# A rebuilt front of a deformable-attention kernel: q in 32x32 tiles, a convolution on two engines, one score product per phase

## The chip, the cores and the metric

The kernel runs on one core of a Trainium2 chip. The core has a matrix engine (TensorE, PE in the rows), three engines for elementwise work (VectorE, DVE; ScalarE, ACT; GpSimd, POOL), a queue engine that issues transfers (SyncE, SP), an on-chip memory of 128 partitions (SBUF) and a smaller one that TensorE writes (PSUM, `ps`, eight banks of 512 numbers a partition). The metric is device time in microseconds (us) of one execution.

## The reference, cut to what matters

Two images of 256 channels, 32x32 pixels, go through three layers: a convolutional block with deformable attention, a linear attention over the 2048 tokens, and 16 experts. The change concerns the first layer alone:

```python
xn = _bn(x, bn1_g, bn1_b)                       # scale and shift a channel
q = _gconv1x1(xn, qw)                           # 8 groups, each 32 channels -> 32
off = conv(q.reshape(16, 32, 32, 32), off_dw_w, stride 4, pad 1)   # one 6x6 filter a channel
off = jax.nn.gelu(off + off_dw_b, approximate=False)
off = jnp.tanh(jnp.einsum('bchw,oc->bohw', off, off_pw_w)) * 4.0   # 2 offsets at 8x8 points
kv = _grid_sample(xn.reshape(16, 32, 32, 32), grid + off)          # bilinear, 64 points a group
k, v = _gconv1x1(kv, kw), _gconv1x1(kv, vw)
pos = grid_q - grid_kv                          # 1024 x 64 pairs of offsets, 16 times
bias = sign(pos) * log1p(abs(pos))              # then a 2 -> 64 -> 64 -> 1 network per pair
attn = softmax(q k^T / sqrt(32) + bias); out = attn v
```

Everything is in float32.

## The kernel before, in words

The program is written by hand, engine by engine: each engine runs its own list in order, and semaphores hold it where it needs another's result. There is no scheduler. What sets the order is the order of the lines in each engine's block and the `wait_ge` lines between them. The program is cut into blocks; a block ends for all engines together.

**The front (first block)** goes from the loads to k and v. SyncE issues the loads in one row: the small columns `cols`, both halves of the image `x_cm` (128 channels each), the weights, the constants, and a second copy of the image by tokens, `x_tm`. VectorE makes `xn` (L407) once both halves are there, and `diag_w`, 36 diagonal matrices that hold the filter (L411). GpSimd clears the padded image `qpad` and later scales the token copy `xt` (L282, L285). TensorE makes q for 128 channels at a time with a block-diagonal weight (L295); ScalarE and VectorE copy it into `qpad` (L354, L423). The convolution is 36 products on TensorE, one for each filter position, accumulated in one bank (L303); each reads `qpad` at every fourth row and column. ScalarE applies GELU (L357), TensorE the pointwise product (L314), ScalarE tanh (L362), and VectorE turns the result into pixel positions in four steps (L428 twice, L432, L434).

Bilinear sampling is a product with hat functions, max(0, 1 - |pixel - position|): for each of 8 token tiles `kt`, ScalarE computes a distance (Abs, L372) and the hat of it (Relu, L378), VectorE multiplies the x hat with the y hat (L439), and TensorE multiplies the image's tokens with it (L325). There are two buffers for the product, so VectorE waits for TensorE two steps back. Between these steps the log offsets are made: the positions go through a small buffer in DRAM to another layout, VectorE subtracts (L442), ScalarE takes Abs, Sign and Ln (L382 to L385), VectorE multiplies (L447), SyncE writes the result to DRAM and reads back two tables of 64 copies each, `tab[0]` and `tab[1]` (L225). Last come the copies of the sampled tokens (L453, L455), k and v (L332, L337), their scaling into `kz` (L468) and the copies of v into `vaug` (L393).

**The main loop (second block)** has 16 phases, one for each group and image, of 32 steps. GpSimd scales the phase's table by the network's first weights (L627). In a step VectorE adds a row and a column of the table (`first`, L717), VectorE or ScalarE, in turn, applies ReLU (L726, L751), TensorE runs the second layer in 64x64 tiles (`second`, L663), ScalarE applies bias and ReLU out of PSUM (L766), and TensorE adds the third layer into the score bank in 128x32 tiles (`third`, L674). Once a phase TensorE adds q k^T to that bank (`scores`, L685), after ScalarE has copied the bank's old content (`keep`, L544); the softmax of the phase before is worked in between (L495 to L538). The half of the keys that a pixel row belongs to is told apart by laying k twice into `kz_now`, with zeros in the other half's place, which GpSimd does in each phase (L639); the score is therefore two products of 128 rows and 512 columns. There are four buffers for the first layer and four for the second, so each engine can run only a few steps ahead of the next.

The blocks behind it (output projection and MLP, linear attention and routing, experts) start when the loop ends.

## Time and profile before

| | |
|---|---|
| median of 3 runs | 1335.4 us (1335.36 to 1336.13) |
| the profiled execution, its own time | 1332.64 us |
| its span from the first to the last instruction | 1330.8 us |
| TensorE busy | 1203.0 us (90%) |
| VectorE busy | 1061.3 us (80%) |
| ScalarE busy | 964.4 us (72%) |
| GpSimd busy | 198.0 us (15%) |

Busy time is an average over very different stages, so the front and the loop are read apart. In a timeline a row gives the start, the length, the engine, the line, what is written from what, how many instructions are merged, and in brackets how long the engine had stood idle and whose end released it. `front_arena` is the front's and the loop's scratch memory, `t_tm` holds `xn` first and the tables later. A float32 product appears as two instructions, called passes here, each with its own weight load (PEld, not shown).

### The profile page before, as it was taken

What the parts mean: (1) busy time and instruction counts of PE and PEld (TensorE: products, weight loads), DVE (VectorE), ACT (ScalarE), POOL (GpSimd) and SP (SyncE); (2) the same over time, 40 slices, a digit from 0 to 9 for tenths busy, and PEclk for the clock granted to TensorE, in tenths of its full rate; (3) what the DMA queues carried; (4) which work ended last, traced back from release to release, by engine and by line L of the source; (5) the groups of instructions that cost most, each with busy time, mean ns of one, the idle gap of its engine ahead of it and who ended that gap; (6) DMA issues with size and microseconds to landing.
All of it is one profiled execution on the core that took longest, in us unless ns stands there. A gap on an engine that the chain in (4) does not pass through costs nothing. (4 is left out here: it accounts for less than half of the span.)

```text
span 1330.8 us, 22358 instructions
## 1 busy us (share of the span) xinstructions
PE 1203.0 (90%) x8893; PEld 500.6 (38%) x8893; DVE 1061.3 (80%) x1411; ACT 964.4 (72%) x1120; POOL 198.0 (15%) x144
## 2 busy tenths in 40 slices
PE   6756999999999999999999999999899979996592
PEld 2442222222222222222222222222488868774351
DVE  3147999999999999999999999999645559895322
ACT  1165999999999999999999999999745524444011
POOL 5102022021021030130220220100000110022104
PEclk9976999999999999999999999999999989997695
DMA  4015011011011011010010110300000010020124
GB/s 189 1 40 198 9 24 33 1 33 33 1 33 33 2 33 33 1 33 23 11 33 1 33 33 1 108 1 1 1 1 1 1 64 2 1 81 24 62 95 131
DMA packets 20965, 47.83 MB, mean 36 GB/s; under 512 B 3144, under 2 KB 8092, under 8 KB 19839
## 3 DMA queue, kind: packets, MB, share of 16 engines
q1 hardware_dynamic: 19328, 42.69, 10.5%
q0 software_dynamic: 1536, 3.72, 0.9%
q8 instruction: 72, 1.18, 0.4%
q14 instruction: 29, 0.24, 0.1%
HBM read 37.40 MB, written 9.48 MB: 35 GB/s over the span
## 5 line engine op out<-in xcount | busy, mean ns | idle before, releaser
L717 DVE TENSOR_TENSOR front_arena<-t_tm 128x1024 f32<-128x1024 f32 x514 | 625.7, 1256 | 30.3 <-PE ps L663 26.0
L766 ACT ACTIVATE front_arena<-ps,cols_sb 128x1024 f32<-128x1024 f32 x512 | 554.9, 1121 | 45.1 <-PE ps L663 45.1
L663 PE MATMUL ps<-front_arena,pbw_sb 64*64 64x512 f32 x4096 | 507.6, 606 | 14.4 <-DVE front_arena L726 10.5
L751 ACT ACTIVATE front_arena<-front_arena 128x1024 f32<-128x1024 f32 x257 | 273.4, 1064 | 7.5 <-DVE front_arena L717 7.5
L674 PE MATMUL ps<-front_arena,pbw_sb 128*32 128x512 f32 x2056 | 274.7, 606 | 0.9 <-ACT front_arena L766 0.9
L663 PEld LDWEIGHTS ps<-front_arena,pbw_sb 64*64 64x64 f32 x4096 | 129.5, 132 | 380.9 <-issue 190.6
L627 POOL TENSOR_SCALAR t_tm<-t_tm,cols_sb 128x1024 f32<-128x1024 f32 x32 | 90.2, 2826 | 607.3 <-DMA t_tm<-log_offsets 607.2
L726 DVE TENSOR_SCALAR front_arena<-front_arena 128x1024 f32<-128x1024 f32 x256 | 175.4, 685 | 0.0
L674 PEld LDWEIGHTS ps<-front_arena,pbw_sb 128*32 128x32 f32 x2056 | 40.5, 108 | 165.3 <-ACT front_arena L766 100.8
L1678 ACT ACTIVATE tail_arena<-ps 128x306 f32<-128x306 f32 x16 | 6.8, 426 | 52.6 <-PE ps L1697 52.6
L991 DVE TENSOR_TENSOR hid_lo<-mlp_arena,hid_hi 128x512 fp32r<-128x512 f32 x32 | 22.1, 692 | 25.9 <-ACT hid_hi L935 25.9
L1131 POOL TENSOR_TENSOR t_tm<-t_tm,rows_sb 128x1024 f32<-128x1024 f32 x4 | 9.6, 2391 | 221.2 <-DVE attn_tm L167 221.2
L882 PE MATMUL ps<-mlp_lo,hid_hi 128*128 128x256 f32 x128 | 38.1, 298 | 0.0
L1753 DVE TENSOR_TENSOR tail_arena<-ps,attn_tm 128x256 f32<-128x256 f32 (+1 forms) x32 | 11.9, 414 | 32.4 <-PE ps L1708 32.4
L883 PE MATMUL ps<-mlp_hi,hid_hi 128*128 128x256 f32 x128 | 36.7, 287 | 0.0
L884 PE MATMUL ps<-mlp_hi,hid_lo 128*128 128x256 f32 x128 | 36.6, 286 | 0.0
L303 PE MATMUL ps<-front_arena 128*128 128x256 f32 x72 | 33.3, 639 | 2.5 <-DVE front_arena L423 2.5
L1396 ACT ACTIVATE tail_arena<-ps 128x256 f32<-128x256 f32 x16 | 6.1, 382 | 40.5 <-PE ps L1209 40.5
L325 PE MATMUL ps<-front_arena,attn_tm 128*128 128x256 f32 x64 | 17.8, 447 | 19.1 <-DVE front_arena L439 19.1
L428 DVE SCALAR_TENSOR_TENSOR front_arena<-front_arena,consts_sb 128x1024 f32<-128x1024 f32 x2 | 2.5, 1226 | 38.6 <-ACT front_arena L362 38.6
L685 PE MATMUL ps<-front_arena 128*128 128x512 f32 x64 | 31.8, 619 | 1.5 <-ACT soft L544 1.5
L930 ACT ACTIVATE mlp_arena<-ps,cols_sb 128x512 f32<-128x512 f32 x32 | 22.0, 687 | 13.1 <-PE ps L859 12.1
(218 smaller groups left out, 1359.4 us busy)
## 6 DMA issues: line engine op xcount, KB each, us to landing
t_tm<-log_offsets SPq DMA_DIRECT2D x64, 256.0 KB, 4.7
x_cm<-in_x_cm SPq DMA_DIRECT2D x2, 1024.0 KB, 6.4
attn_tm<-in_x_tm SPq DMA_DIRECT2D x1, 2048.0 KB, 14.4
mlp_w_sb<-in_mlp_t SPq DMA_DIRECT2D x2, 1024.0 KB, 6.6
ew_a_sb<-in_ew_t SPq DMA_DIRECT2D x1, 2048.0 KB, 13.5
expert_in<-front_arena SPq DMA_DIRECT2D x4, 512.0 KB
mlp_w_sb<-in_ew_t SPq DMA_DIRECT2D x1, 2048.0 KB, 7.3
attn_tm<-in_expert_b SPq DMA_DIRECT2D x1, 2048.0 KB, 7.0
```

The costliest lines, as they stand in the source:

```text
L303: last = pe.matmul(ps[:, 0, 0:CT * NB * J], diag_w[:, k], qpad[:, :, ky:ky + DS * (JW - 1) + 1:DS, kx:kx + DS * (JW - 1) + 1:DS], start=k ...
L627: nc.gpsimd.tensor_scalar(t, t, cols[:, C_W1 + co:C_W1 + co + 1], pb1 if co else 0.0, ALU.mult, ALU.add).then_inc(tab_ready, 1)
L663: last = pe.matmul(ps[i * HID:(i + 1) * HID, bank(s) + j, :], w2[r], h1[r, i * IB:(i + 1) * IB], start=True, stop=True)
L674: last = pe.matmul(ps[n * DH:(n + 1) * DH, SIM, :], strip[:, JU - 1 - u:JU - 1 - u + DH], h2[:, t % H2_RING, j], start=False, stop=t >= JF ...
L685: last = pe.matmul(ps[:, SIM, :], kz_now[:, i].rearrange("p g i u -> p (g i u)"), q[:, i * (W // NI):(i + 1) * (W // NI)], start=i == 0, s ...
L717: nc.vector.tensor_tensor(z1[:, s % Z_RING], tab[b][0][:, f, :].unsqueeze(1).to_broadcast([P, W, W]), tab[b][1][:, f, :].unsqueeze(2).to_b ...
L726: nc.vector.tensor_scalar(z, z, 0.0, None, ALU.max).then_inc(h1_ready_v, 1)
L751: nc.scalar.activation(z, z, ACT.Relu).then_inc(h1_ready_a, 1)
L766: nc.scalar.activation(h2[:, s % H2_RING].rearrange("p j n -> p (j n)"), ps[:, bank(s):bank(s) + 2, :].rearrange("p a n -> p (a n)"), ACT. ...
L882: pe.matmul(y, hid_hi[:, m, tok], mlp2_lo[:, m], start=False, stop=False, skip_group_check=True)
L883: pe.matmul(y, hid_hi[:, m, tok], mlp2_hi[:, m], start=False, stop=False, skip_group_check=True)
L884: last = pe.matmul(y, hid_lo[:, m, tok], mlp2_hi[:, m], start=False, stop=m == MT - 1, skip_group_check=True)
```

## The change

In the front, q is computed with 32x32 weights, one per group, into four column tiles of the array: the four combinations of image and upper or lower image half. So a PSUM bank holds one group, and its 128 partitions hold image, half and channel; `qpad` keeps rows by their place modulo 4. Rows that the other half's filter needs come from 32 more small products (`q_edge`). The filter's last row, 6 positions, stays on TensorE; VectorE computes the other 30 as multiply-add steps into two accumulators in turn. The token copy of the image is no longer loaded and scaled by GpSimd, but made by 32 transposes on TensorE, which ScalarE copies. SyncE loads smaller weights, and each image half has its own semaphore. ScalarE loads its GELU table at the start. The pointwise product uses four row tiles; the constants of the pixel positions are folded, so that one VectorE step per coordinate is left. In the hats, VectorE does `min(d, 1) - 1` for five of the eight token tiles and for x, and ScalarE keeps Relu for tiles 1, 4 and 6; there are three distance buffers. Log offsets are laid out on 128 partitions instead of 64. Sampling is done in 128x32 tiles into one bank, k in 32x64 tiles with image on the partitions, and `kz` is written once with the zeros in place. The first table is scaled inside the front, one half by VectorE and one by ScalarE.

In the loop, GpSimd starts with the second table, `kz_now` and its copies are gone, and the score is one product of 64 rows per phase.

```diff
+HQ = IB // W
+Q_PHASE = HQ // DS + 1
+PE_TAPS = 6
+ACT_HATS = (1, 4, 6)
...
+            def tap(k):
+                ky, kx = divmod(k, KS)
+                y0 = (ky - 1) % DS * Q_PHASE + (ky - 1) // DS
+                return qpad[:, y0:y0 + JG, :, kx:kx + DS * (JW - 1) + 1:DS].rearrange("p y g x -> p (y g) x")
...
+                sp.dma_start(qkv_w, a["qkv_w"]).then_inc(ld_w, 16)
+                sp.dma_start(x_cm[:, 0], a["x_cm"][:, 0]).then_inc(ld_x[0], 16)
+                sp.dma_start(consts[:, 0:P], a["consts"][:, 0:P]).then_inc(ld_ident, 16)
+                sp.dma_start(x_cm[:, 1], a["x_cm"][:, 1]).then_inc(ld_x[1], 16)
+                sp.dma_start(consts[:, P:], a["consts"][:, P:]).then_inc(ld_rest, 16)
...
-                nc.gpsimd.memset(qpad, 0.0).then_inc(cleared, 1)
...
-                    for n in range(NB * NI):
-                        pe.matmul(ps[:, ct * NB * NI + n, :], qkv_w["q"][:, ct],
-                                  xn[:, ct, n * IB:(n + 1) * IB], start=True, stop=True).then_inc(q_done, 1)
+                    for gl in range(GL):
+                        r = slice(gl * DH, (gl + 1) * DH)
+                        for b in range(NB):
+                            for i in range(NI):
+                                n = b * NI + i
+                                last = pe.matmul(ps[n * DH:(n + 1) * DH, ct * GL + gl, :], wq[r, ct],
+                                                 xn[r, ct, half(b, i, IB)], start=True, stop=True)
+                        last.then_inc(q_done, 1)
...
+                                n = b * NI + i
+                                at = b * HW + (HQ - i) * W
+                                last = pe.matmul(ps[n * DH:(n + 1) * DH, gl, ct * W:(ct + 1) * W], wq[r, ct],
+                                                 xn[r, ct, at:at + W], start=True, stop=True)
...
+                            last = pe.transpose(ps[:, 4 + n % 4, (i * CT + ct) * P:(i * CT + ct + 1) * P],
+                                                xn[:, ct, at:at + P], ident)
+                    last.then_inc(xt_turned, 1)
...
-                for k in range(KS * KS):
-                    ky, kx = divmod(k, KS)
-                    last = pe.matmul(
-                        ps[:, 0, 0:CT * NB * J], diag_w[:, k],
-                        qpad[:, :, ky:ky + DS * (JW - 1) + 1:DS, kx:kx + DS * (JW - 1) + 1:DS],
-                        start=k == 0, stop=k == KS * KS - 1)
+                pe.wait_ge(edge_kept, NB * NI)
+                for k in range(PE_TAPS):
+                    last = pe.matmul(ps[:, 0, 0:G * JG * JW], diag_w[:, k], tap(KS * KS - PE_TAPS + k),
+                                     start=k == 0, stop=k == PE_TAPS - 1)
...
-                        last = pe.matmul(ps[:, cb, 0:GL * J], xt[:, b * KT + kt, ct * P:(ct + 1) * P],
-                                         w[:, ct, :, b, :], start=kt == 0, stop=kt == KT - 1)
+                        for gl in range(GL):
+                            c0 = ct * P + gl * DH
+                            last = pe.matmul(ps[gl * DH:(gl + 1) * DH, 1, cb * J:(cb + 1) * J],
+                                             xt[:, b * KT + kt, c0:c0 + DH], w[:, ct, gl, b, :],
+                                             start=kt == 0 and cb == 0, stop=kt == KT - 1, skip_group_check=True)
...
+                nc.scalar.activation(warm_f, cols[:, C_PB3:C_PB3 + 1], ACT.Gelu)
...
+                for kt in range(KT):
+                    if kt >= 3:
+                        act.wait_ge(hat_ready, kt - 2)
+                    nc.scalar.activation(dist[:, kt % 3], pix[:, 1], ACT.Abs,
+                                         bias=neg_px[:, kt + 1:kt + 2]).then_inc(dist_ready, 1)
+                    if kt - 1 in ACT_HATS:
+                        hat_act(kt - 1)
...
+                act.wait_ge(u_loaded[0], 16 * 2 * JS)
+                nc.scalar.activation(tab[0][1], tab[0][1], ACT.Identity, scale=cols[:, C_W1 + 1:C_W1 + 2], bias=pb1)
+                act.wait_ge(samp_done, KT)
+                act.wait_ge(kv_ready, 1)
+                nc.scalar.activation(twice(1), kv.rearrange("p c (g u) -> p c g u", g=JG), ACT.Copy).then_inc(twice_a, 1)
...
+                taps = [*range(KS, KS * KS - PE_TAPS), *range(KS)]
+                for n, k in enumerate(taps):
+                    w = cols[:, C_DWW + k:C_DWW + k + 1]
+                    if k == 0:
+                        dve.wait_ge(edge_kept, NB * NI)
+                    if n < 2:
+                        nc.vector.tensor_scalar(acc[:, n], tap(k), w, None, ALU.mult).then_inc(tap_done, 1)
+                    else:
+                        dve.wait_ge(tap_done, n - 1)
+                        nc.vector.scalar_tensor_tensor(acc[:, n % 2], tap(k), w, acc[:, n % 2], ALU.mult, ALU.add
...
+                dve.wait_ge(conv_done, 1)
+                nc.vector.tensor_tensor(acc[:, 0].rearrange("p n x -> p (n x)"),
+                                        acc[:, 0].rearrange("p n x -> p (n x)"), ps[:, 0, 0:G * JG * JW],
+                                        ALU.add).then_inc(conv_ready, 1)
...
+                def hat_vector(src):
+
+                    n_v[0] += 1
+                    nc.vector.tensor_scalar(src, src, 1.0, 1.0, ALU.min, ALU.subtract).then_inc(hat_v, 1)
...
+                    if kt not in ACT_HATS:
+                        dve.wait_ge(dist_ready, kt + 2)
+                        hat_vector(d)
+                    dve.wait_ge(hat_v, n_v[0])
+                    if kt >= 2:
+                        dve.wait_ge(samp_done, kt - 1)
+                    if kt in ACT_HATS:
+                        dve.wait_ge(hat_a, ACT_HATS.index(kt) + 1)
+                        nc.vector.scalar_tensor_tensor(hat[:, kt % 2], d, -1.0, wx, ALU.mult, ALU.mult
+                                                       ).then_inc(hat_ready, 1)
+                    else:
+                        nc.vector.tensor_tensor(hat[:, kt % 2], wx, d, ALU.mult).then_inc(hat_ready, 1)
...
+                    if kt == U_AFTER + 1:
+                        dve.wait_ge(mag_ready, 1)
+                        nc.vector.tensor_tensor(pos, mag, sgn, ALU.mult).then_inc(u_ready, 1)
...
+                nc.vector.tensor_copy(twice(0), sampled).then_inc(kv_ready, 1)
+                dve.wait_ge(u_loaded[0], 16 * 2 * JS)
+                nc.vector.tensor_scalar(tab[0][0], tab[0][0], cols[:, C_W1:C_W1 + 1], None, ALU.mult)
...
-                nc.gpsimd.memset(kz_now, 0.0).then_inc(kz_ready, 1)
-                pool.wait_ge(kz_ready, 1)
                 for g in range(G):
                     for b in range(NB):
-                        pool.wait_ge(u_loaded[b], g * (32 * JS) + 32 * JS)
-                        table(b)
-                        pool.wait_ge(kz_free, g * 2 + (b + 1))
-                        for i in range(NI):
-                            nc.gpsimd.tensor_copy(
-                                kz_now[:, i, :, i, :],
-                                kz[:, g * 2 + b].rearrange("p (g u) -> p g u", g=JG)
-                            ).then_inc(kz_ready, 1)
+                        if g + b >= 1:
+                            pool.wait_ge(u_loaded[b], g * (32 * JS) + 32 * JS)
+                            table(b)
 
             @block.tensor
...
-                    pe.wait_ge(kz_ready, p * NI + 3)
-                    q = qpad[:, p // (NB * GL) * NB + p % NB, 1:1 + W, 1:1 + W]
-                    for i in range(NI):
-                        last = pe.matmul(ps[:, SIM, :], kz_now[:, i].rearrange("p g i u -> p (g i u)"),
-                                         q[:, i * (W // NI):(i + 1) * (W // NI)],
-                                         start=i == 0, stop=False, skip_group_check=True)
-                    last.then_inc(kz_free, 1)
+                    g, b = divmod(p, NB)
+                    r = slice(b * HID, (b + 1) * HID)
+                    pe.matmul(ps[:, SIM, :], kz[r, g].rearrange("p g i u -> p (g i u)"),
+                              q_rows(r, g), start=True, stop=False, skip_group_check=True)
 
...
-                            if k == 0:
-                                dve.wait_ge(tab_ready, g * 4 + 2 * (b + 1))
+                            if k == 0 and p >= 1:
+                                dve.wait_ge(tab_ready, 2 * p)
```

The following rows are instructions of an engine in program order, equal ones in a row merged, with the line, what is written from what, and the shape; after the change the lines are those of the changed file. First TensorE in the front before: q (L295), convolution (L303), pointwise product (L314), sampling (L325), k and v.

```order
L295 MATMUL ps<-t_tm,front_arena 128x512 x8
L303 MATMUL ps<-front_arena 128x256 x36
L314 MATMUL ps<-front_arena 128x128 x16
L325 MATMUL ps<-front_arena,attn_tm 128x256 x32
L332 MATMUL ps<-front_arena 128x128 x2
L337 MATMUL ps<-front_arena 128x128 x4
L228 UNCONDITIONAL_BRANCH
```

And now: q (L319), edge rows (L332), transposes (L345), convolution (L352), pointwise product (L362), sampling (L373), k (L384), v (L390).

```order
L319 MATMUL ps<-t_tm,front_arena 32x512 x32
L332 MATMUL ps<-t_tm,front_arena 32x32 x32
L345 MATMUL ps<-consts_sb,t_tm 128x128 x32
L352 MATMUL ps<-front_arena 128x256 x6
L362 MATMUL ps<-front_arena 128x256 x8
L373 MATMUL ps<-front_arena,attn_tm 32x64 x128
L384 MATMUL ps<-front_arena 64x64 x16
L390 MATMUL ps<-front_arena 128x128 x4
```

The convolution shrinks from 36 products to 6; edge rows and transposes are new ahead of it; sampling has four times as many products, of a quarter of the columns.

TensorE at the first score before, between the second layer (L663) and the third (L674):

```order
L674 MATMUL ps<-front_arena,pbw_sb 32x512 x4
L663 MATMUL ps<-front_arena,pbw_sb 64x512 x8
L685 MATMUL ps<-front_arena 128x512 x2
L674 MATMUL ps<-front_arena,pbw_sb 32x512 x4
L663 MATMUL ps<-front_arena,pbw_sb 64x512 x8
L674 MATMUL ps<-front_arena,pbw_sb 32x512 x4
```

And now (second layer L747, score L768, third layer L758):

```order
L747 MATMUL ps<-front_arena,pbw_sb 64x512 x8
L758 MATMUL ps<-front_arena,pbw_sb 32x512 x4
L747 MATMUL ps<-front_arena,pbw_sb 64x512 x8
L768 MATMUL ps<-front_arena 128x512
L758 MATMUL ps<-front_arena,pbw_sb 32x512 x4
L747 MATMUL ps<-front_arena,pbw_sb 64x512 x8
```

Of the two products at this place one is left; nothing else moves.

VectorE in the front before, from the normalized image (L407) to the first hat products (L439):

```order
L407 TENSOR_SCALAR t_tm<-x_cm,s_col,cols_sb 128x2048 x2
L411 TENSOR_TENSOR front_arena<-consts_sb,cols_sb 128x4608
L418 TENSOR_SCALAR front_arena<-rows_sb 128x256
L419 COPY front_arena<-rows_sb 128x256
L423 COPY front_arena<-ps 128x16x32 x4
L428 SCALAR_TENSOR_TENSOR front_arena<-front_arena,consts_sb 128x1024 x2
L432 TENSOR_SCALAR front_arena<-front_arena 128x2048
L434 TENSOR_SCALAR front_arena<-front_arena 128x2048
L439 TENSOR_TENSOR front_arena<-front_arena 128x1024 x5
```

And now, with the taps at L495 and L498, the positions at L515, the hats at L524 and their products at L541 and L538:

```order
L473 TENSOR_SCALAR t_tm<-x_cm,s_col,cols_sb 128x2048
L479 TENSOR_TENSOR front_arena<-consts_sb,cols_sb 128x768
L473 TENSOR_SCALAR t_tm<-x_cm,s_col,cols_sb 128x2048
L485 COPY front_arena<-ps 128x4x4x32 x3
L495 TENSOR_SCALAR front_arena<-front_arena,cols_sb 128x256 x2
L498 SCALAR_TENSOR_TENSOR front_arena<-front_arena,cols_sb 128x256 x28
L501 TENSOR_TENSOR front_arena<-front_arena 128x256
L503 TENSOR_TENSOR front_arena<-front_arena,ps 128x256
L510 COPY soft<-consts_sb 128x17 x2
L515 SCALAR_TENSOR_TENSOR front_arena<-front_arena,consts_sb 128x1024 x2
L524 TENSOR_SCALAR front_arena<-front_arena 128x1024 x2
L541 TENSOR_TENSOR front_arena<-front_arena 128x1024
```

Thirty taps and two sums stand between q's copies and the positions, and the hats' first half has come over from ScalarE.

## Rows read from the trace of the kernel before

**Rows 1.** Stages: stretch, length, busy us (and count) by engine, PEclk, DMA share, GB/s.

```profile
22.00:56.00 34.00, 33.30 (x72) 15.60 (x72) 0.14 (x1) 0.39 (x1) 15.64 (x2) 0.95 0.00 0
...
115.00:946.00 831.00, 824.67 (x6552) 219.73 (x6552) 795.98 (x863) 784.18 (x802) 109.84 (x59) 1.00 0.10 25
```

**Rows 2.** Timeline of the first 115 us.

```profile
9.16 2.60 DVE L407 TENSOR_SCALAR t_tm<-x_cm,s_col,cols_sb 128x2048 f32<-128x2048 f32 x2 [4.44 <-DMA x_cm<-in_x_cm]
...
10.65 9.13 PE L295 MATMUL ps<-t_tm,front_arena 128*128 128x512 f32 x16 [10.65 <-DVE t_tm L407]
...
12.49 0.34 PEld L295 LDWEIGHTS ps<-t_tm,front_arena 128*128 128x128 f32 x1 [0.52 <-issue]
...
13.35 0.34 PEld L295 LDWEIGHTS ps<-t_tm,front_arena 128*128 128x128 f32 x1 [0.52 <-issue]
...
22.28 33.30 PE L303 MATMUL ps<-front_arena 128*128 128x256 f32 x72 [2.50 <-DVE front_arena L423]
...
55.62 0.47 ACT L357 ACTIVATE front_arena<-ps,cols_sb 128x256 f32<-128x256 f32 x1 [34.76 <-PE ps L303]
...
64.49 1.23 DVE L434 TENSOR_SCALAR front_arena<-front_arena 128x2048 f32<-128x2048 f32 x1
...
72.41 10.73 PE L325 MATMUL ps<-front_arena,attn_tm 128*128 128x256 f32 x40 [12.37 <-DVE front_arena L439]
...
84.20 1.28 ACT L385 ACT_TABLE_LOAD   x1
...
89.71 1.21 DVE L447 TENSOR_TENSOR t_tm<-t_tm 64x1024 f32<-64x1024 f32 x1
...
93.98 5.17 SPq L225 DMA_DIRECT2D t_tm<-log_offsets  x8
96.99 0.41 DVE L453 COPY front_arena<-ps 32x256 f32<-32x256 f32 x1 [2.16 <-PE ps L325]
...
104.54 2.17 ACT L393 ACTIVATE soft<-ps,consts_sb 128x128 f32<-128x128 f32 x8 [12.93 <-PE ps L337]
...
111.06 3.16 DVE L717 TENSOR_TENSOR front_arena<-t_tm 128x1024 f32<-128x1024 f32 x2 [1.16 <-issue]
```

**Rows 3.** Groups by line, first 145 us: count, busy us, mean ns, idle before.

```profile
L439 DVE TENSOR_TENSOR front_arena<-front_arena 128x1024 f32<-128x1024 f32 x8 | 9.8, 1223 | 17.1 <-ACT front_arena L378 12.6 <-PE ps L325 4.5
...
L378 ACT ACTIVATE front_arena<-front_arena 128x1024 f32<-128x1024 f32 x9 | 9.3, 1040 | 0.0
L372 ACT ACTIVATE front_arena<-front_arena,consts_sb 128x1024 f32<-128x1024 f32 x8 | 9.2, 1144 | 0.2
```

**Rows 4.** Timeline of the loop around one score.

```profile
431.27 1.95 PE L663 MATMUL ps<-front_arena,pbw_sb 64*64 64x512 f32 x16
...
433.17 1.99 PE L685 MATMUL ps<-front_arena 128*128 128x512 f32 x4
...
435.09 1.07 PE L674 MATMUL ps<-front_arena,pbw_sb 128*32 128x512 f32 x8
...
437.25 2.36 DVE L717 TENSOR_TENSOR front_arena<-t_tm 128x1024 f32<-128x1024 f32 x2 [0.41 <-PE ps L663]
437.25 1.11 ACT L766 ACTIVATE front_arena<-ps,cols_sb 128x1024 f32<-128x1024 f32 x1 [1.18 <-PE ps L663]
```

**Rows 5.** The score's line: duration ns min/median/max, first and last start.

```profile
L685 PE MATMUL ps<-front_arena x64: 592/593/697, 122.4 to 898.5; 128*128 128x512 f32 x64
```

**Rows 6.** Timeline of TensorE in the linear attention: small tiles and transposes.

```profile
1114.71 0.73 PE L1242 MATMUL ps<-tail_arena 32*128 32x128 f32 x16
1115.37 0.71 PE L1253 MATMUL ps<-tail_arena 128*128 128x128 f32 x4
```

**Rows 7.** Timeline of VectorE: multiply-add with a per-partition factor.

```profile
1246.67 6.42 DVE L1744 SCALAR_TENSOR_TENSOR t_tm<-tail_arena,x_cm,t_tm 128x256 f32<-128x256 f32 x16
```

**Rows 8.** Groups of the page: ScalarE copies of 256 elements out of PSUM.

```profile
L1396 ACT ACTIVATE tail_arena<-ps 128x256 f32<-128x256 f32 x16 | 6.1, 382 | 40.5 <-PE ps L1209 40.5
```

**Rows 9.** Transfers of the page: KB each, us to landing.

```profile
t_tm<-log_offsets SPq DMA_DIRECT2D x64, 256.0 KB, 4.7
```

401 lines of the change are left out of this document (203 added, 198 removed).

## The prediction

> **What bounds the kernel now.** I read the stages first [rows 1], then the timeline of the first 115 us [rows 2], then one phase of the main loop. There are three: the front up to 107 us, the main loop, of which [rows 1] has 115 to 946 us with TensorE busy for 824.67 of 831, and the MLP, attention and experts behind it, which the change leaves as they are. In the front no engine is the bound throughout: the work is one chain. It waits for the image (VectorE starts at 9.16), runs q on TensorE (10.65 to 19.8), convolves on TensorE for 33.30 us, goes through ScalarE from 55.62, reaches the pixel positions at 65.72, ends sampling just before 96.99, and ends at 106.71 with the last copy of v [rows 2]. While TensorE convolves, VectorE and ScalarE are busy for 0.14 and 0.39 us of 34 [rows 1]: this is where the front can be shortened.
>
> In the loop, one phase takes (898.5 - 122.4) / 15 = 51.7 us [rows 5]. In [rows 4] TensorE goes from one group to the next without a hole: 16 passes of the second layer in 1.90 us, the score in 1.92 (433.17 to 435.09), the third layer in 1.07. After the score ScalarE stands idle for 1.18 us and VectorE for 0.41 us, both waiting for TensorE. So TensorE sets the phase there, and a shorter score shortens the phase as long as it takes away no more than those 1.18 us.
>
> **The change, part by part.** Times are those of the profiled execution (span 1330.8, its own time 1332.6 us; the median of the runs is 2.8 above that).
>
> *Image and q.* Both halves of the image (2 MB) are there at 9.16, and VectorE then needs 1.30 us a half [rows 2]. After the change the first half is waited for alone, with 1.23 MB issued up to it. By bytes alone that is 1.23/2.03 x 9.16 = 5.6 us; without any gain it is 9.16; I take 6.6, nearer the first, since the queue is the same. The first half is normalized at 7.9 and q starts at 8.0 (was 10.65). Each product is two passes (8 matmuls are 16 passes in [rows 2]); q is now 64 passes of 512 columns in 32x32 tiles, in groups of four column tiles. No row shows 32x32 tiles. The nearest is the second layer: 64x64 tiles, four at a time, 1.90 us for 16 passes [rows 4], so 0.95 us for a group of 8. In [rows 2] the weight loads of the early q passes are 0.86 us apart (12.49 and 13.35); five such and eleven of (9.13 - 5 x 0.86) / 11 = 0.44 make up the 9.13 us: the passes start at the lower of TensorE's two clock levels, 1.2 GHz, and go on at 2.4. So a group costs 2 x 0.86 = 1.72 early on. Four groups at 2 x 1.72 + 2 x 0.95 = 5.3 end at 13.3, four more at 17.1, and VectorE has copied the last bank at 18.0. Bounds: all sixteen tiles side by side, paced like [rows 6] (16 passes in 0.66 us, 0.041 each) and held only by the second image half: 13.2; one pass behind the other at 0.44: 36.
>
> *Convolution.* 36 products of 256 columns cost 72 passes, 33.30 / 72 = 0.46 us each; sampling's 256-column passes cost 10.73 / 40 = 0.27 [rows 2]. The difference is the moving operand, which the convolution reads at every fourth element. Now VectorE does 30 taps of 256 elements and TensorE 6. The same VectorE instruction with a per-partition factor, unit stride, takes 6.42 / 16 = 0.40 us [rows 7]: 12.0 us, so 18.0 to 30.0, and 0.5 for the sum. TensorE has in that time 64 short passes for the edge rows (0.045: 3 us, to 20.1), 32 transposes (0.71 / 4 = 0.18: 5.7, to 26), whose copies ScalarE does beside them, and 12 passes at 0.46, to 31.6. With 0.7 for the hand-over and the last sum the GELU starts at 32.3 instead of 55.62: -23.3. VectorE's 30 taps have 1.1 us of slack against TensorE.
>
> At this place the Trainium skill speaks against the change. The row shows 0.46 against 0.27 us for the same 256 columns [rows 2]. The Trainium skill, Advanced Engine Details and Errata, section SBUF Cachelines, says that SBUF is read in 16-byte lines and that an access pattern which takes a new line at every access pays a penalty; the convolution's rows agree with it. By that rule VectorE's taps, which step 16 bytes, would pay as well. What that would cost is worked out below, among the rivals.
>
> *GELU to pixel positions.* Was 55.62 to 65.72: 10.1 us. Now GELU 0.5, the first tile of the pointwise product 0.9, eight tanh copies of 256 elements at 0.30 to 0.38 [rows 8] (2.7), and one VectorE step of 1.25 instead of four (two more cancel into constants, the other half runs beside tanh): 5.35, so 37.65. -4.75. The GELU table, loaded at the start, is off this path.
>
> *Hats and sampling.* Was 65.72 to 96.99: 31.3 us, paced by ScalarE, which did both Abs (1.14) and Relu (1.04) of each step [rows 3]. Now Relu is VectorE's in five of eight steps, as a step with constants (1.23 us for 2048 elements at L434 in [rows 2], so 0.62 to 0.69 for 1024); products stay 1.22 [rows 3]. I stepped both engines through their waits: the offsets' position at +6.2, logarithm ready at +9.3 (ScalarE waits 1.9 for the position; behind it stand Abs 3 and the 1.28 us table load [rows 2]), VectorE waits from +8.1 to +10.4 for Abs 3, u ready at +13.0, last product at +20.05. Sampling's 32 passes a step at 0.041 are 1.3 us, hidden under VectorE's 1.8; the last one and the hand-over add 1.7. Sum 21.7: 59.35. -9.6.
>
> *Tail of the front.* Was 96.99 to 106.71: 9.7. The table of log offsets used to be loaded well before the loop asked for it; now ScalarE and VectorE scale the first table inside the front, so its load is on the path. Before, u was ready at 90.92 and its loads were issued from 93.98 [rows 2]: 3.06. After: u at 50.65, loads from 53.7, four of them issued in 2.6, the last landed 4.7 later [rows 9]: 61.0. Behind ScalarE's wait stand its scaling (1.1), half of the doubled kv (0.4), v's 8 passes (1.4) and the copies of v (4 x 0.38): 65.6, against 106.71: -41.1 in all so far. Sampling done at 59.35 is hidden by that load.
>
> *Start of the loop.* GpSimd no longer holds the first table: VectorE's 1.16 us of waiting at 111.06 [rows 2] goes: -1.1.
>
> *Score.* One product of 64 rows for two of 128: 2 passes instead of 4, 1.92 / 2 = 0.96 us less a phase [rows 4], 16 phases: -15.4. What is late next: ScalarE, which keeps 1.18 - 0.96 = 0.22 us of its idle time. VectorE's 0.41 is less than 0.96, so it falls 0.55 behind; it is let off two copies of kz by GpSimd beside it, and in [rows 4] TensorE never waits for it.
>
> Sum: -41.1 - 1.1 - 15.4 = -57.6. 1332.6 - 57.6 = 1275.0, and with the 2.8 to the median 1277.8: I predict 1278.
>
> **Rivals.**
> 1. *Row groups overlap too.* The sixteen tiles run side by side and q ends at 13.2 instead of 17.1: 1274. For it: passes of four row tiles in [rows 6] start 0.041 us apart. Against: no row has more than four tiles at once.
> 2. *Strided taps.* VectorE pays for the stride what TensorE pays, 0.46 - 0.27 = 0.19 us a tap: 30 x 0.59 = 17.8, VectorE ends at 36.7 with its sums and TensorE is no longer the later: +4.5, 1282. For it: the convolution's passes. Against: at 1.22 us for 1024 elements [rows 3] VectorE takes 1.2 ns for each, TensorE at unit stride 0.44 / 512 = 0.86, so VectorE has more time for a line. This is what the rule of the Trainium skill named above would make of the taps.
> 3. *The score's gain goes into another wait.* The score waits for ScalarE's copy of the last scores, and 0.96 us would be spent there: 15 us less gain, 1293. For it: ScalarE has only 0.22 us left. Against: it stood idle after each score, so it is not the late one.
> 4. *Slower than before: the 32-row tiles run one pass behind the other, and a sixteenth of the array at work leaves the clock at its lower level in q.* Then q costs 64 x 0.86 = 55.0 instead of 9.1 (+45.9), 96 passes of edges and k cost 0.71 / 4 = 0.18 each [rows 6] instead of 0.045 (+13), and sampling 256 x 0.18 = 46 instead of hiding under 20 (+26): +85, 1363. It decides where the three together pass 57.6 us. Against: the 0.041 us of the row tiles in [rows 6]. For it: no row shows this shape.
>
> **How the numbers follow.** Forecast 0.45, rival 1 0.2, rival 2 0.2, rival 3 0.1, rival 4 0.03, the rest 0.02. The image's bounds (-1.0 to +2.6) and half a microsecond a wait over some ten hand-overs stand on top of each. Rivals 1 and 2 lie at 1274 and 1282; with the bounds of the image and rival 3 the range is 1265 to 1296. A run of this kernel can be told from no change at about 0.2% (2.7 us), and only rival 4 does not reach that far: faster 0.96, same 0.01, slower 0.03.
>
> **What would show it.** In the profile after: q's passes end near 17 (13 for rival 1, over 30 for rival 4); taps 0.40 us apart (0.59 for rival 2); the GELU near 32; last copy of v near 66, behind the table's load and not behind sampling; two score passes a phase, the third layer 0.96 us behind their start, and phases of 50.8 us. If the phases stay at 51.7 the loop's step is wrong; if the front ends over 75, the tiles are.

## The result, and the profile after

The changed kernel takes 1277.3 us (median of 4 runs, 1276.3 to 1281.1) against 1335.4: a ratio of 0.9569, interval 0.9557 to 0.9582. The forecast was 1278. The number is right, but two of the steps behind it were wrong by about the same amount in opposite directions, and that they cancelled is luck. The profiled execution took 1277.9 us, its span 1276.1; the forecast for it was 1275.0.

First the timeline of the front after the change, which answers [rows 2].

```profile
8.71 2.02 PE L319 MATMUL ps<-t_tm,front_arena 32*32 32x512 f32 x32 [8.71 <-DVE t_tm L473]
...
11.21 2.02 PE L319 MATMUL ps<-t_tm,front_arena 32*32 32x512 f32 x32 [0.48 <-DVE t_tm L473]
...
13.39 1.29 DVE L485 COPY front_arena<-ps 128x512 f32<-128x512 f32 x2 [1.64 <-PE ps L319]
...
14.83 5.04 PE L345 MATMUL ps<-consts_sb,t_tm 128*128 128x128 f32 x32 [0.72 <-DVE front_arena L485]
15.51 16.42 DVE L498 SCALAR_TENSOR_TENSOR front_arena<-front_arena,cols_sb 128x256 f32<-128x256 f32 x28
...
19.71 5.68 PE L352 MATMUL ps<-front_arena 128*128 128x256 f32 x12
...
32.88 0.51 ACT L415 ACTIVATE front_arena<-front_arena,cols_sb 128x256 f32<-128x256 f32 x1 [12.17 <-DVE front_arena L503]
...
33.53 0.81 PE L362 MATMUL ps<-front_arena 32*128 32x256 f32 x4 [8.15 <-ACT front_arena L415]
```

q is done at 13.2, in two short bursts, and the second burst is held only by the second image half. Then VectorE convolves without a hole until 31.9, and TensorE, which has its 12 convolution passes done at 25.4, waits 8.15 us for the GELU. So VectorE is the later of the two by 6.5 us. The tail of the front and the start of the loop:

```profile
50.56 0.68 DVE L549 TENSOR_TENSOR front_arena<-front_arena 128x512 f32<-128x512 f32 x1
...
54.23 5.30 SPq L231 DMA_DIRECT2D t_tm<-log_offsets  x8
...
57.17 1.23 DVE L541 TENSOR_TENSOR front_arena<-front_arena 128x1024 f32<-128x1024 f32 x1
...
61.78 1.24 ACT L451 ACTIVATE t_tm<-t_tm,cols_sb 128x1024 f32<-128x1024 f32 x1 [6.61 <-DMA t_tm<-log_offsets]
...
63.47 2.05 PE L390 MATMUL ps<-front_arena 128*128 128x128 f32 x8 [2.66 <-ACT front_arena L454]
65.56 1.57 ACT L458 ACTIVATE soft<-ps,consts_sb 128x256 f32<-128x256 f32 x4 [2.23 <-PE ps L390]
67.38 0.95 POOL L722 MEMSET front_arena<- 128x1024 f32 x1 [65.56 <-POOLq L234]
...
70.15 2.29 DVE L798 TENSOR_TENSOR front_arena<-t_tm 128x1024 f32<-128x1024 f32 x2
```

ScalarE stands 6.61 us before the table of log offsets lands at 61.78, and v queues behind it: doubling, passes, copies, to 67.13. L722 is the first instruction behind the front's block, so its start marks the block's end.

One score in the loop after the change, which answers [rows 4], and the score's line with its least, median and longest duration and its first and last start, which answers [rows 5]:

```profile
385.06 1.95 PE L747 MATMUL ps<-front_arena,pbw_sb 64*64 64x512 f32 x16
...
386.96 1.14 PE L768 MATMUL ps<-front_arena 64*128 64x512 f32 x2
...
388.03 1.07 PE L758 MATMUL ps<-front_arena,pbw_sb 128*32 128x512 f32 x8
...
390.19 1.12 ACT L847 ACTIVATE front_arena<-ps,cols_sb 128x1024 f32<-128x1024 f32 x1 [0.33 <-PE ps L747]
```

```profile
L768 PE MATMUL ps<-front_arena x32: 597/650/706, 81.2 to 843.8; 64*128 64x512 f32 x32
```

From the second layer's start to the third layer's there are 2.97 us (388.03 - 385.06) where there were 3.82 in [rows 4]; ScalarE's idle time behind the score is 0.33 instead of 1.18, VectorE's is gone. Loop and tail are best cut at TensorE's first pass of the loop and ScalarE's last copy of the score bank, here before and then after:

```profile
114.97 3.69 PE L663 MATMUL ps<-front_arena,pbw_sb 64*64 64x512 f32 x16 [10.53 <-DVE front_arena L726]
...
946.33 0.69 ACT L544 ACTIVATE soft<-ps,cols_sb 128x512 f32<-128x512 f32 x1 [1.46 <-PEq L554]
```

```profile
74.04 3.69 PE L747 MATMUL ps<-front_arena,pbw_sb 64*64 64x512 f32 x16 [8.52 <-DVE front_arena L807]
...
891.66 0.69 ACT L636 ACTIVATE soft<-ps,cols_sb 128x512 f32<-128x512 f32 x1 [1.45 <-PEq L646]
```

| stretch | forecast | measured |
|---|---|---|
| front, to the last copy of v | -41.1 (65.6) | -39.6 (106.71 to 67.13) |
| from there to the loop's first pass | -1.1 | -1.4 (8.26 to 6.91) |
| loop, to the last score copy | -15.4 | -13.7 (831.36 to 817.62) |
| blocks behind the loop | 0 | 0.0 (384.47 to 384.44) |
| span | -57.6 | -54.7 |

### The profile page after: what moved, and what is told of

Read it like the earlier page. It is cut to its first block and busy times, and to the rows that moved or that the text cites. A ratio compares the mean times of both kernels' runs of the same rounds, so it can differ in the third digit from the quotient of the medians.

```text
span 1276.1 us, 22841 instructions
## 1 busy us (share of the span) xinstructions
PE 1151.4 (90%) x9149; PEld 473.0 (37%) x9149; DVE 1067.4 (84%) x1431; ACT 962.8 (75%) x1129; POOL 150.4 (12%) x108
## 5 line engine op out<-in xcount | busy, mean ns | idle before, releaser
L847 ACT ACTIVATE front_arena<-ps,cols_sb 128x1024 f32<-128x1024 f32 x512 | 555.0, 1121 | 32.4 <-PE ps L747 32.3
L747 PE MATMUL ps<-front_arena,pbw_sb 64*64 64x512 f32 x4096 | 507.6, 606 | 12.4 <-DVE front_arena L807 8.5
L758 PE MATMUL ps<-front_arena,pbw_sb 128*32 128x512 f32 x2056 | 274.5, 606 | 0.9 <-ACT front_arena L847 0.9
L747 PEld LDWEIGHTS ps<-front_arena,pbw_sb 64*64 64x64 f32 x4096 | 129.6, 132 | 378.6 <-issue 201.6
L758 PEld LDWEIGHTS ps<-front_arena,pbw_sb 128*32 128x32 f32 x2056 | 40.5, 108 | 165.6 <-ACT front_arena L847 113.3
L935 PE MATMUL ps<-xn_hi,z_lo 128*128 128x512 f32 x64 | 26.3, 411 | 2.8 <-ACT xn_hi L1003 1.6
L1578 DVE RECIPROCAL tail_arena<-tail_arena 128x256 f32<-128x256 f32 x16 | 27.9, 1743 | 0.0
L1807 PE MATMUL ps<-consts_sb,tail_arena 128*128 128x128 f32 x32 | 7.8, 425 | 22.2 <-DVE tail_arena L1840 22.2
L1079 DVE TENSOR_TENSOR t_tm<-ps,rows_sb 128x256 f32<-128x256 f32 x16 | 6.8, 423 | 24.6 <-PE ps L965 24.6
```

The source lines that it names most:

```text
L747: last = pe.matmul(ps[i * HID:(i + 1) * HID, bank(s) + j, :], w2[r], h1[r, i * IB:(i + 1) * IB], start=True, stop=True)
L758: last = pe.matmul(ps[n * DH:(n + 1) * DH, SIM, :], strip[:, JU - 1 - u:JU - 1 - u + DH], h2[:, t % H2_RING, j], start=False, stop=t >= JF ...
L847: nc.scalar.activation(h2[:, s % H2_RING].rearrange("p j n -> p (j n)"), ps[:, bank(s):bank(s) + 2, :].rearrange("p a n -> p (a n)"), ACT. ...
L1578: link(nc.vector.reciprocal(rk[:, t % 2], rk[:, t % 2]))
```

## The experiments

Each starts from the changed kernel unless said otherwise. Marks of the front and loop are read from the trace: the GELU's start, the block's end, the start of the first pass of the first score, and the start of the last pass of the last one. As the second experiment shows, whole times scatter by 4 us for a reason that lies behind the loop.

**Does q run sixteen tiles at once?**

```diff
-  ..., wq[r, ct], xn[r, ct, half(b, i, IB)], start=True, stop=True)
+  ..., wq[0:DH, ct], xn[0:DH, ct, half(b, i, IB)], start=True, stop=True)
```

> All four groups of an image half take the first 32 rows (weights and channels of the first group), so q is that of other channels; the passes are as many and as long. Theory (tiles in different row groups run side by side, sixteen at once): now only the four column tiles can overlap, 32 passes of a half are 8 rows of four. At the low pace of 0.86 us that is 6.9, at the high one of 0.43 it is 3.5; with the low pace first, about 5.3 and then 3.5. q ends near 17.6 instead of 13.2, GELU starts near 37 (35 to 42) instead of 32.9, the time is 1282 (1280 to 1287). Rival (the order of issue or the column tiles alone set the pace, rows do not matter): both bursts stay at 2.02 us, GELU at 32.9, the time at 1277 within 2.

The time is 1289.2 us (ratio 0.9658, 0.9641 to 0.9674). The timeline:

```profile
12.25 0.62 ACT L401 ACTIVATE front_arena<-ps 128x512 f32<-128x512 f32 x1 [1.02 <-PE ps L319]
13.95 0.62 ACT L401 ACTIVATE front_arena<-ps 128x512 f32<-128x512 f32 x1 [1.09 <-PE ps L319]
...
41.37 0.51 ACT L415 ACTIVATE front_arena<-front_arena,cols_sb 128x256 f32<-128x256 f32 x1 [11.02 <-DVE front_arena L503]
```

Copies now come 1.70 us apart, one for each bank of four column tiles with two passes each: 0.85 us a pass, and no overlap across banks. q ends at 22.4 instead of 13.2, and the GELU starts 8.5 us later. So different row groups do run side by side; with that taken away, q is four at a time as the forecast had it. The theory's size was short (q ends 9.2 us later instead of 4.4), because it let the pace rise to 0.43 us within the first burst, and in q it never rose. Whether 0.85 is TensorE's pace or that of small tiles is left to the last experiment.

**How much of a time is the change's?** The changed kernel once more.

> The changed kernel once more, as the measure for the runs beside it. Theory (what differs between executions of one kernel lies in the blocks behind the loop, where TensorE's granted clock dips at another moment each time): GELU at 32.9, first score at 81.2, last at 843.8, each within 0.4, and from the last score copy to the end anything from 383 to 388 us. Rival (the front and the loop vary as well): these marks move by more than 1 us.

The time is 1280.5 us (ratio 0.9573, 0.9559 to 0.9588). GELU 32.6, first score 81.0, last 843.6: all within 0.3 of the first profile; the block ends at 66.9, 0.5 earlier. But the tail behind the last score copy has 387.9 us (span 1279.4 minus 891.48) instead of 384.4. A table of stretches (PE, PEld, DVE, ACT, POOL busy, then the granted clock), first of the changed kernel, then of its repeat, shows the first place where they part:

```profile
1016.66:1041.66 25.00, 16.98 (x110) 14.05 (x110) 14.91 (x34) 7.59 (x20) 4.92 (x6) 0.93 0.22 85
```

```profile
1016.00:1041.00 25.00, 17.79 (x103) 14.76 (x101) 12.45 (x31) 7.32 (x19) 4.64 (x6) 0.80 0.23 85
```

TensorE is idle for about a third of this stretch, behind the MLP, and is granted 0.93 on average in the first execution and 0.80 in the second, with the same program. Until then the two run alike; here the repeat falls 2.4 us behind, loses 3.5 more between 240 and 280 us behind the last score copy, and wins back 2.3 later. The profiles of all these experiments but one (392) have tails between 383.2 and 388.0 us, whatever was changed in the front. The clock of this stretch goes with them: in the 25 us that start 125 us behind the last score copy it is 0.93 in each profile with a tail up to 384.5, before and after the change, 0.80 to 0.85 in those from 386.7 to 388.0, and 0.69 in the one of 392. No run set this clock by itself, so that it is the cause is argued and not shown. A gain of 2 us in the front is therefore read from its marks and not from the time.

**What does a tap pay for?** The filter reads neighbouring pixels.

```diff
-  qpad[:, y0:y0 + JG, :, kx:kx + DS * (JW - 1) + 1:DS]
+  qpad[:, y0:y0 + JG, :, kx:kx + JW]
```

> The filter's positions read neighbouring pixels instead of every fourth one, so the convolution's values are others; counts and sizes stay. Theory (the step of 16 bytes is what a tap pays for): VectorE's 28 taps fall from 0.586 to 0.40 us each and end near 26.7 instead of 31.9, TensorE's 12 passes fall from 0.47 to 0.27 and end near 23; GELU starts near 27.7, 5.2 earlier, and the time is 1272. Rival (each tap waits for the one before it or two before it on the same accumulator, and that wait sets the pace): taps stay at 0.58 to 0.59, GELU at 32.9, the time at 1277 within 2; only TensorE's passes get shorter.

```profile
15.20 11.17 DVE L498 SCALAR_TENSOR_TENSOR front_arena<-front_arena,cols_sb 128x256 f32<-128x256 f32 x28
19.96 2.97 PE L352 MATMUL ps<-front_arena 128*128 128x256 f32 x12
...
27.32 0.51 ACT L415 ACTIVATE front_arena<-front_arena,cols_sb 128x256 f32<-128x256 f32 x1 [6.37 <-DVE front_arena L503]
```

A tap takes 11.17 / 28 = 0.399 us instead of 16.42 / 28 = 0.586, a pass 0.25 instead of 0.47, and the GELU starts 5.6 us earlier. The rival (the wait between taps on one accumulator) falls. The last score starts 6.0 us earlier too (837.8); the time is 1275.4 and not 1272, because this execution's tail has 387.6 us.

**Can TensorE take more of the filter?**

```diff
-PE_TAPS = 6
+PE_TAPS = 11
```

> TensorE takes 11 of the 36 filter positions, VectorE 25. Theory (VectorE's taps alone decide when the GELU starts, TensorE is done 6.5 us before them): VectorE loses five taps of 0.586, 2.9 us, and ends near 29.0; TensorE gains ten passes of 0.473 and ends near 30.1; the larger diagonal weights take VectorE 0.8 us more, of which 0.4 delays the second image half. GELU starts near 31.4, 1.5 earlier, the time is 1276 (1275 to 1277). Rival (strided reads of both engines get in each other's way, so that TensorE's further passes slow VectorE's taps or are slowed): GELU not before 32.5, the time at 1277 or above.

```profile
14.74 6.54 PE L345 MATMUL ps<-consts_sb,t_tm 128*128 128x128 f32 x32 [0.73 <-DVE front_arena L485]
15.44 13.57 DVE L498 SCALAR_TENSOR_TENSOR front_arena<-front_arena,cols_sb 128x256 f32<-128x256 f32 x23
21.12 10.27 PE L352 MATMUL ps<-front_arena 128*128 128x256 f32 x22
...
31.49 0.42 DVE L503 TENSOR_TENSOR front_arena<-front_arena,ps 128x256 f32<-128x256 f32 x1 [2.03 <-PE ps L352]
```

GELU at 31.95, 0.9 earlier; the time, 1278.9, tells nothing. Taps take 13.57 / 23 = 0.59 and passes 0.47 as before, beside each other for 8 us, so the rival's contention is not there. The GELU's start lies between the theory's 31.4 and the rival's 32.5. The balance tipped instead: the transposes took 6.54 us in this execution (5.04 in the first), and VectorE's last sum waits 2.03 us for TensorE. Nine positions, tried in a combination below, do better: the GELU starts at 31.0 to 31.2 there.

**Is the score on TensorE's path?** The score product is issued a second time.

```diff
+                    pe.matmul(ps[:, SIM, :], kz[r, g].rearrange("p g i u -> p (g i u)"),
+                              q_rows(r, g), start=False, stop=False, skip_group_check=True)
```

> The score product is issued twice into the same bank, so q k counts double; everything else stays. Theory (the score's passes stand on TensorE's path in the loop): two more passes take 0.9 to 1.0 us a phase, the phase goes from 50.84 to 51.7 or 51.8, and the time to 1291 to 1293, as far above as the loop was shortened. Rival (the loop got shorter because GpSimd no longer copies the keys and scales the first table, and the score hides behind ScalarE's wait): the phase stays under 51.1, the time under 1282.

```profile
443.79 1.14 PE L768 MATMUL ps<-front_arena 64*128 64x512 f32 x2 [0.19 <-ACT soft L636]
...
444.78 1.04 PE L770 MATMUL ps<-front_arena 64*128 64x512 f32 x2
...
445.74 1.06 PE L758 MATMUL ps<-front_arena,pbw_sb 128*32 128x512 f32 x8
```

The second product takes 0.96 us (445.74 - 444.78), the last score starts at 857.1 instead of 843.8, and the time is 1292.9 (ratio 0.9691, 0.9672 to 0.9710). Two passes more in each phase put the last score 13.3 us back (the first only 0.2), about the 13.7 that two passes fewer had given. That GpSimd's copies of the keys are gone is not where the loop's gain came from.

**What holds v in the tail?** ScalarE doubles the sampled tokens before it waits for the table, not behind it.

```diff
-                act.wait_ge(u_loaded[0], 16 * 2 * JS)
-                nc.scalar.activation(tab[0][1], tab[0][1], ACT.Identity, ...
...
                 nc.scalar.activation(twice(1), kv.rearrange("p c (g u) -> p c g u", g=JG), ...
+                act.wait_ge(u_loaded[0], 16 * 2 * JS)
+                nc.scalar.activation(tab[0][1], tab[0][1], ACT.Identity, ...
```

> ScalarE doubles the sampled tokens for v before it waits for the first table of log offsets; nothing else differs. Theory (in the front's tail v stands behind the table only because of ScalarE's order): doubling at 60.0 instead of 62.9, v's passes done by 62.6, the copies of v directly behind the table's scaling, 63.0 to 64.6; block end 64.9 instead of 67.4, first score 78.7 instead of 81.2, 2.5 us less in front and loop together. Rival (the table or the keys decide when the block ends): block end at 66.9 or later, first score within 0.5 of 81.2.

```profile
60.73 2.08 PE L390 MATMUL ps<-front_arena 128*128 128x128 f32 x8
...
62.91 1.55 ACT L458 ACTIVATE soft<-ps,consts_sb 128x256 f32<-128x256 f32 x4
64.72 0.95 POOL L722 MEMSET front_arena<- 128x1024 f32 x1 [62.89 <-POOLq L234]
```

Block end 64.72 instead of 67.38 (66.90 in the repeat), first score 77.9 instead of 81.2 (81.0). Moving one instruction up ScalarE's list took 2.2 to 2.7 us off the front. The time is 1276.2 (ratio 0.9554, 0.9541 to 0.9567), 4 us under the repeat beside it, though the two intervals overlap.

**Does the low clock cost anything at the loop's start?**

```diff
+                for _ in range(4):
+                    pe.matmul(ps[:, TURN, :], ident, x_cm[:, 0, 0, 0:IB], start=True, stop=True)
                 pe.wait_ge(sim0, 1)
```

> TensorE runs four further products of 512 columns, whose result nobody reads, at the start of the loop's block, while it waits for the first layer. Theory (the loop's first steps are held by TensorE's low clock, granted 0.50 from 33 to 79 us): with work from 67.5 on the granted clock is back at 1.00 by 75, the first 16 passes take 2 instead of 3.69 us, the first score starts at 79.7 (79.2 to 80.2) instead of 81.2, and the last as much earlier. Rival (VectorE holds the first steps, it works without a hole from 70 to 80 us beside GpSimd): the clock rises as said, but the first score moves by less than 0.4 us.

```profile
67.40:74.00 6.60, 5.53 (x16) 2.22 (x20) 6.19 (x5) 1.06 (x1) 6.53 (x3) 0.80 0.96 370
74.00:76.00 2.00, 2.00 (x23) 0.35 (x15) 2.00 (x3) 1.47 (x2) 2.00 (x1) 1.00 0.97 402
```

The granted clock is 0.80 on average in the stretch of the added work and 1.00 behind it; in the changed kernel it was 0.50 to 0.52 (the lower level, 1.2 GHz) until 79. The first 16 passes take 1.95 us instead of 3.69. From block end to first score there are 12.3 us (66.72 to 79.0) instead of 14.1 in the repeat (66.90 to 81.0): 1.8 us, which the loop keeps to its end. The time, 1279.1, is not told apart from the repeat's.

**Is the table of log offsets what the front ends on?**

```diff
-ACT_HATS = (1, 4, 6)
+ACT_HATS = (4, 6)
-        U_AFTER = 2
+        U_AFTER = 1
-                    if kt == U_AFTER + 1:
+                    if kt == U_AFTER:
```

> The log offsets are made one sampling step earlier on ScalarE and VectorE, their last product two steps earlier, and ScalarE's ReLU takes tiles 4 and 6 instead of 1, 4 and 6. Theory (behind sampling the front waits for the table of log offsets; stepping both engines through their waits gives u ready at 46.5 instead of 51.2 and the last hat product at 57.5 instead of 58.4): the table is there at 57, before sampling ends, ScalarE and VectorE scale it without waiting, the doubling of the sampled tokens starts at 59.3, the copies of v end at 63.9; block end 64.2 instead of 67.4, first score 78.0. Rival (the stall only moves into sampling, since ScalarE's logarithm then holds up the distances that VectorE waits for): last hat product at 60 or later, block end at 66 or later.

```profile
44.97 0.69 DVE L549 TENSOR_TENSOR front_arena<-front_arena 128x512 f32<-128x512 f32 x1 [1.30 <-ACT front_arena L448]
...
55.58 1.23 DVE L541 TENSOR_TENSOR front_arena<-front_arena 128x1024 f32<-128x1024 f32 x1
56.15 1.24 ACT L451 ACTIVATE t_tm<-t_tm,cols_sb 128x1024 f32<-128x1024 f32 x1 [2.56 <-DMA t_tm<-log_offsets]
...
63.09 0.95 POOL L722 MEMSET front_arena<- 128x1024 f32 x1 [61.26 <-POOLq L234]
```

u is ready at 45.7 instead of 51.2 and the last hat product ends at 56.8 instead of 58.4, so the stall did not move into sampling. The table is there at 56.15, before sampling ends; block end 63.1, first score 76.7. The time is 1276.0, ratio 0.9539 (0.9525 to 0.9554), below the repeat's interval.

**A version that beats both.** Nine positions on TensorE, offsets early, work at the loop's start, and v in two banks, of which VectorE copies one and ScalarE the other:

```diff
-PE_TAPS = 6
+PE_TAPS = 9
...
-  last = pe.matmul(ps[:, 2, cb * P:(cb + 1) * P], kv_twice[:, cb], ...
+  last = pe.matmul(ps[:, 2 + cb // NB, cb % NB * P:(cb % NB + 1) * P], kv_twice[:, cb], ...
```

> Together: log offsets a step earlier, 9 filter positions on TensorE, the four products that nobody reads at the loop's start, and v in two PSUM banks, of which VectorE copies one and ScalarE the other. Theory (each takes away another wait on the one chain, so they add up): GELU at 31.1 (VectorE's 27 taps still last, three taps of 0.586 less), block end near 60.8 instead of 67.4 (4.1 for the offsets, 1.7 for the taps, 0.8 for the copies), first score at 72.7 instead of 81.2, the last as much earlier; behind it 384 to 388 us as before, so the time is 1271 (1269 to 1273). Rival (what is late next takes most of it: TensorE's passes behind the taps, as with 11 positions, or the landing of the table): GELU at 32 or later or block end past 62.5, first score past 74.5, the time at 1273 or above.

GELU at 31.17, block end 61.0, first score 73.3, last 835.8; the time is 1271.9, ratio 0.9531 (0.9516 to 0.9545). The repeat:

> The combination once more, beside the kernel with work ahead of q. Theory (the changes add up, and executions differ only behind the loop): GELU at 31.2, first score at 73.3, last at 835.8, each within 0.5; the time 1270 to 1275. Rival (the first run was a favourable one): first score after 75 or a time of 1277 and above, as the changed kernel has it.

GELU at 31.0, block end 60.4, first score 72.7, last 835.3; 1270.0, ratio 0.9527 (0.9506 to 0.9548). The steps add up: 6 to 7 us at the block's end, 8 in front and loop together, and both intervals lie below that of the changed kernel.

**More work for TensorE in sampling.** On top of the combination, one product that nobody reads behind each sampling step, and two behind the last.

```diff
+                    if kt < KT - 1:
+                        pe.matmul(ps[:, 0, 0:IB // 2], ident, x_cm[:, 0, 0, 0:IB // 2], start=True, stop=True)
...
+                for _ in range(2):
+                    pe.matmul(ps[:, 0, 0:IB // 2], ident, x_cm[:, 0, 0, 0:IB // 2], start=True, stop=True)
```

> The same, and one product of 256 columns that nobody reads behind each sampling step but the last, two behind the last. Theory (TensorE's granted clock of 0.50 from 33 us on comes from its idle time, and with more work it rises in sampling): granted 1.00 from about 50 us, the last sampling step 0.6 us instead of 1.08, v's passes 1.05 instead of 2.08; block end 1.3 us before that of the combination without it, the time 1 us below. Rival (the work is too little to raise the clock, and stands in the way): granted 0.50 until the loop, v as slow as before and up to 0.9 us later behind the last two products; block end 0 to 1.5 us after that of the other.

The stretch from 45 to 58 us, of the combination and then of this kernel, and the last sampling step and v of the latter:

```profile
45.00:58.00 13.00, 7.40 (x225) 5.84 (x226) 10.86 (x14) 8.49 (x9) 0.00 (x0) 0.50 0.77 181
```

```profile
45.00:58.00 13.00, 11.09 (x245) 7.49 (x246) 11.20 (x14) 8.15 (x9) 0.00 (x0) 0.78 0.76 184
```

```profile
55.11 0.65 PE L373 MATMUL ps<-front_arena,attn_tm 128*32 128x64 f32 x32 [0.58 <-DVE front_arena L545]
...
57.17 1.16 PE L394 MATMUL ps<-front_arena 128*128 128x128 f32 x8
```

The clock rises, the last step takes 0.65 instead of 1.08 us, v's passes 1.16 instead of 2.08, and the block ends at 60.07, 0.9 us before the combination's first run and 0.3 before its second. Of that, 0.35 and 0.17 us were there at the GELU's start already (30.82), ahead of the added work, and the two runs of the combination differ by 0.4 from the GELU to the block's end. So the faster passes are shown, and a gain in the front is not told apart from the scatter. Nor does the time, 1272.1, show one over 1271.9.

**Why a pass of q takes 0.85 us.** On top of the combination, four products of 448 columns ahead of q.

```diff
+                for _ in range(4):
+                    pe.matmul(ps[:, 7, 0:QKV_END], qkv_w[:, 0:P], qkv_w, start=True, stop=True)
```

> The combination, and four products of 448 columns that nobody reads on TensorE ahead of q, while the image loads. What is open: a pass of q takes 0.85 us in 32x32 tiles, either because TensorE starts at its low pace, as the first passes of the kernel before do, or because such tiles are that slow. Theory (low pace): with work from 4 us on the second burst of 32 passes takes 1.1 to 1.3 us instead of 2.02, a pass about 0.6 instead of 1.06 us, the transposes behind it 4.7 instead of 5 to 6.5; the convolution starts 0.8 us earlier, GELU at 30.4 instead of 31.2. Rival (the tiles themselves): passes stay at 1.03 to 1.06 us, both bursts at 2.02, GELU at 31.2.

q's line, of the changed kernel and of this one (least, median and longest duration in ns), and the second burst:

```profile
L319 PE MATMUL ps<-t_tm,front_arena x64: 1029/1056/1058, 8.7 to 12.2; 32*32 32x512 f32 x64
```

```profile
L321 PE MATMUL ps<-t_tm,front_arena x64: 587/600/612, 8.9 to 11.8; 32*32 32x512 f32 x64
```

```profile
11.19 1.15 PE L321 MATMUL ps<-t_tm,front_arena 32*32 32x512 f32 x32 [1.10 <-DVE t_tm L475]
```

The same passes take 0.60 us instead of 1.06, a burst 1.15 instead of 2.02, the transposes 3.76 where the two runs of the combination had 6.21 and 5.52, and the GELU starts at 30.33 where they had 31.17 and 30.99. It was TensorE's low pace and not the tiles. The time is 1271.1 (ratio 0.9521, 0.9505 to 0.9536), not told apart from the combination's.

## Why the prediction came out right, and where its steps did not

**The image and q.** Half an image is normalized at 8.6 (forecast 7.9) and q starts at 8.7. From there the forecast let four tiles run at a time and had q end at 17.1. That term failed: it ended at 13.2, which was rival 1. That rival 1 hits the tenth is luck: at its 0.041 us a pass the second burst would take 1.3 us and not 2.02, and from its measured start at 11.2 it would end at 12.5. The sixteen tiles run side by side; with their row groups made equal, q ends 9.2 us later. The forecast also let the pace rise after two groups. It stayed low through both bursts, and in the experiment with one row group through 14 us; two rounds of 0.85 and the staggered starts make the 2.02 us of a burst.

**The taps.** 30 taps at 0.40, the row of a unit-stride instruction, were forecast; they cost 0.586. That was rival 2, which priced a tap at 0.59 from the stride's cost on TensorE. The argument against it, that VectorE takes 1.2 ns for an element and so has time for a new line at each, was wrong: unit stride gives 0.399, so a step of 16 bytes costs VectorE 0.187 us per 256 elements, as much as the 0.19 that was read off TensorE. The Trainium skill (Advanced Engine Details and Errata, section SBUF Cachelines) says that a different 16-byte line at every access is penalized. The trace agrees: 0.586 against 0.399 us a tap on VectorE, 0.47 against 0.25 us a pass on TensorE. Only steps of 4 and 16 bytes were run, so the size of a line is not shown here. The rule was cited ahead of the result and given less weight than the argument about element rates.

**The sum of the two.** The rivals were priced at -3.9 and +4.5 us and given 0.2 each; both came, a case that the forecast did not name. Together they make +0.6, and the GELU started at 32.88 instead of 32.3. So the hit at this mark is luck. Each error alone would have been seen: with unit stride the GELU starts at 27.3, with one row group at 41.4. "VectorE's 30 taps have 1.1 us of slack against TensorE" was therefore wrong in sign: TensorE was done 6.5 us before VectorE.

**GELU to sampling.** Positions end at 38.36, 0.7 us behind the forecast's 37.65; 0.6 of that comes from the GELU's start. From there the stepped schedule held: offsets' position at +6.1 (+6.2), logarithm at +9.3 (+9.3), u ready at +12.9 (+13.0), last product at +20.0 (+20.05). Sampling was hidden behind VectorE as said, at 1.08 us a step. The copy of the sampled tokens starts at 59.60, 0.25 late.

**The tail.** The load of the table ends last, as forecast, at 61.78 (61.0; 0.6 of the 0.8 stand already at u, which was ready at 51.24 and not 50.65). Behind it v's passes took 2.05 us and not 1.4, at a granted clock of 0.50, and ScalarE's scaling 1.24 for 1.1. With the landing's 0.8 that makes up the 1.5 us by which the last copy of v was late. The forecast's own terms behind the load (1.1, 0.4, 1.4 and 4 x 0.38) add up to 65.4 and not to the 65.6 written there; the hand-over ahead of v's passes, 0.14 us in the trace, is in none of them. That v had to stand behind the load was taken for given; it was ScalarE's order, and moving one instruction gave 2.2 to 2.7 us.

**The loop.** TensorE sets the phase, the score's two passes were on its path, and rival 3 (the gain spent in another wait) did not come: ScalarE keeps 0.33 us. The term was mis-sized: 0.96 us a phase were forecast, half of four passes' time, and 13.74 / 16 = 0.86 came. The interval from score to third layer is 1.07 us for two passes where four had 1.92, so they do not halve. That is 1.7 us of the 2.9 by which the profiled execution missed its forecast; the 1.5 us of the front are the rest, less 0.3 at the loop's start. The 2.8 us added to get from the profiled execution to the median did not apply: the stretch behind the loop differs by more than that between executions, and the profile of the changed kernel was near its median. That this cancels the 2.9 is luck once more.

**Rival 4** (one pass behind the other at the low clock level) was half right in its premise, since q did stay at the low pace, and wrong in its mechanism, since the tiles overlap.

## What to carry to other kernels

When work moves from one engine to another, look at its access pattern before its element rate: a step of 16 bytes cost VectorE 0.586 us for 256 elements instead of 0.399 here, and TensorE 0.47 instead of 0.25. A forecast that hits its total has to be checked at each mark, because two errors of 4 us that cancel teach more than the total does. Where an engine's list puts a wait for a late transfer ahead of work that doesn't need it, moving that work up is a cheap gain: 2.2 to 2.7 us for one instruction here.

## What the runs showed of the hardware

Sixteen 32x32 tiles of float32 passes run side by side: 32 passes of 512 columns take 2.02 us at the low pace and 1.15 at the high one, against 6.8 at the low pace (four banks at 1.70) when all share one row group.

At the start of the program the column of the granted clock reads 1.00 while passes take 1.06 us that take 0.60 after 5.2 us of other work on TensorE. There the duration of a pass tells the pace, and the column does not. Later, with TensorE idle between short bursts, the column does show it: 0.50 from 33 us to the loop, and 0.78 on average between 45 and 58 us in the run whose added products fill the gaps.

Behind the loop, the same program spends 384 or 388 us, in the changed kernel's two profiles and again in the combination's two, and TensorE's granted clock in one stretch of 25 us is 0.93 in the short case and 0.80 in the long one. A quarter of a per cent of this kernel's time goes with that dip.
